# Attention's V tile at 17 columns a head, and its ones rows filled by a DMA

## The diff under test

`vv` has 17 columns a head in place of 32, and the zero fill is gone. As the 15 other partitions of each head's group in bank 6 are no longer written by the products, VectorE clears the bank once before the first one. The ones rows of `k6` are written by a DMA that SyncE issues behind the stage's 13 small loads; its source is `ones16`, which GpSimd now fills first.

```diff
-        vv = sb("vv", [P, NT, NH, 2 * DH], F32)
+        vv = sb("vv", [P, NT, NH, DH + 1], F32)
...
             def _(sp):
                 for dst, src in loads:
                     sp.dma_start(dst, d[src]).then_inc(loaded, 16)
+                sp.wait_ge(v_set, 1)
+                sp.wait_ge(consts_set, 1)
+                sp.dma_start(k6[ROWS:ROWS + 3].rearrange("o i h (n p) -> o (i h n) p", p=P),
+                             ones16[0:3, None, :].to_broadcast([3, SLOTS * HG * TB, P])).then_inc(k_ones_set, 16)
+
...
             def _(pool):
-                pool.memset(vv[:], 0.0).then_inc(v_set, 1)
+                pool.memset(ones16[:], 1.0).then_inc(consts_set, 1)
+                pool.memset(vv[:, :, :, DH:DH + 1], 1.0).then_inc(v_set, 1)
                 pool.wait_ge(v_set, 1)
-                pool.memset(vv[:, :, :, DH:DH + 1], 1.0).then_inc(v_set, 1)
-                pool.wait_ge(v_set, 2)
-                pool.memset(k6[ROWS:ROWS + 3], 1.0).then_inc(k_ones_set, 1)
-                pool.wait_ge(k_ones_set, 1)
-                pool.memset(ones16[:], 1.0).then_inc(consts_set, 1)
                 pool.memset(so_far[:, 0], 0.0).then_inc(consts_set, 1)
...
-                    dve.wait_ge(v_set, 2)
+                    dve.wait_ge(v_set, 1)
...
                 split(NG - 1)
+                dve.wait_ge(v_kept, NG)
+                dve.memset(k.ps[6][:], 0.0).then_inc(pv_clear, 1)
...
-                        pe.wait_ge(k_ones_set, 1)
+                        pe.wait_ge(k_ones_set, 16)
...
+                    if g == 0 and kt == 0:
+                        pe.wait_ge(pv_clear, 1)
...
-                        last = pe.matmul(k.ps[6][32 * h:32 * h + 32, :], vv[:, TB * b + kt, hg * HG + h, :],
+                        last = pe.matmul(k.ps[6][32 * h:32 * h + DH + 1, :], vv[:, TB * b + kt, hg * HG + h, :],
```

More of the change, by code:

```diff
@@ L1204, in attend_and_route @@
         max_split, max_turned, max_out = sem("max_split"), sem("max_turned"), sem("max_out")
-        scored, exp_done, pv_done = sem("scored"), sem("exp_done"), sem("pv_done")
+        scored, exp_done, pv_done, pv_clear = sem("scored"), sem("exp_done"), sem("pv_done"), sem("pv_clear")
         mixed_kept, mixed_turned = sem("mixed_kept"), sem("mixed_turned")
```

## What the kernel has to compute

```python
x1 = layernorm(x, ln1_g, ln1_b)
q = (x1 @ wq).reshape(B, S, NH, dh)          # B, S, NH, dh = 4, 1024, 8, 16
k = (x1 @ wk).reshape(B, S, NH, dh)
v = (x1 @ wv).reshape(B, S, NH, dh)
scores = jnp.einsum('bqhd,bkhd->bhqk', q, k) * dh ** (-0.5)
p = jax.nn.softmax(scores, axis=-1)
attn_out = jnp.einsum('bhqk,bkhd->bqhd', p, v).reshape(B, S, H) @ wo
x = x + attn_out
...
```

## Baseline

| | before |
|---|---|
| median of 3 runs | 1248.28 us (1247.79 to 1257.44) |
| profiled execution: its own time | 1250.04 us |
| its span in the profile | 1248.2 us |
| mean granted TensorE clock | 0.886 of full |
| TensorE, VectorE, ScalarE, GpSimd busy | 924.1, 774.2, 569.1, 466.3 us |
| attention stage, first and last work | 461.6 us, about 1,000 us |
| 460 to 480 us: VectorE busy, GpSimd busy, TensorE and ScalarE busy | 18.27 us, 18.75 us, 0 us |
| GpSimd's memset of `ones16`, of the column of ones | 0.20 us, 0.53 us |
| the 13 small loads: issued, each landing after | 461.56 to 467.6 us, 1.8 to 2.1 us |
| one BATCH_NORM_STATS2 of 128 columns at 480 us | 0.28 us |

### One profiled run, no edit

How to read it: one execution, slowest core, us unless ns; L and a number is a source line. 1 busy time by engine, 2 the same in 40 slices (tenths; PEclk the granted TensorE clock), 3 DMA queues, 4 the chain that set the end, 5 groups by cost and what they waited for, 6 DMA issues and landing times. The chain is left out here.

```text
span 1248.2 us, 16968 instructions
## 1 busy us (share of the span) xinstructions
PE 924.1 (74%) x5279; PEld 545.0 (44%) x5279; DVE 774.2 (62%) x2222; ACT 569.1 (46%) x1005; POOL 466.3 (37%) x657
## 2 busy tenths in 40 slices
PE   2388504999388852619999999999999831999990
PEld 1254402867267751401333333323333221999980
DVE  3255784237876439419998888889888221544535
ACT  0335116014343104610666676666766810765653
POOL 6741241060365433530001243145125343455654
PEclk9999999589678875855999999999999965999995
DMA  2210006081000000690003223031200071898916
GB/s 56 53 37 1 0 0 238 1 339 70 1 1 1 1 14 1 139 215 2 2 2 53 31 39 64 1 58 32 35 2 10 10 307 36 293 336 277 299 27 204
DMA packets 64569, 102.59 MB, mean 82 GB/s; under 512 B 12551, under 2 KB 46199, under 8 KB 63444
## 3 DMA queue, kind: packets, MB, share of 16 engines
q1 hardware_dynamic: 55700, 90.77, 25.1%
q0 software_dynamic: 6656, 8.44, 2.4%
q10 hardware_dynamic: 2112, 2.10, 0.5%
HBM read 75.74 MB, written 30.80 MB: 85 GB/s over the span
## 5 line engine op out<-in xcount | busy, mean ns | idle before, releaser
L1463 DVE TENSOR_REDUCE att_maxes<-psum 128x1 f32<-128x512 f32 x512 | 325.5, 683 | 45.1 <-PE psum L1694 38.4
L1655 ACT ACTIVATE rt_arena<-psum 128x1024 f32<-128x1024 f32 x256 | 252.9, 1022 | 147.9 <-PE psum L1713 145.4
L1694 PE MATMUL psum<-rt_arena 96*128 96x512 bf16 x512 | 188.7, 404 | 19.8 <-DVE att_maxes L1463 10.1
L1713 PE MATMUL psum<-rt_arena 99*128 99x512 bf16 x512 | 153.2, 382 | 0.5 <-DMA rt_arena<-max_dram 0.2
L1726 PE MATMUL psum<-rt_arena,att_vv 128*32 128x512 f32 x1024 | 136.2, 604 | 0.6 <-ACT rt_arena L1655 0.6
L1694 PEld LDWEIGHTS psum<-rt_arena 96*128 96x128 bf16 x512 | 49.7, 97 | 194.7 <-DVE att_maxes L1463 143.8
L1991 ACT ACTIVATE moe_he<-psum,rt_b 128x256 f32<-128x256 f32 x256 | 102.0, 475 | 51.0 <-PE psum L2016 50.7
L1923 POOL DMA_INDIRECT y_dram<-moe_ye,moe_dest x80 | 77.9, 974 | 84.9 <-DVE moe_ye L1971 58.5
L1376 POOL TENSOR_SCALAR att_neg_max<-att_row_max 128x16 f32<-128x16 f32 x16 | 4.1, 258 | 221.7 <-DVE att_row_max L1470 221.7
L2016 PE MATMUL psum<-moe_xe_t,rt_arena 128*128 128x128 f32 (+1 forms) x512 | 81.4, 303 | 0.7 <-DVE moe_xe_t L1963 0.4
L2022 PE MATMUL psum<-rt_arena,moe_he 128*128 128x128 f32 x632 | 81.0, 275 | 1.0 <-ACT moe_he L1991 1.0
(11 more groups left out here) (301 smaller groups left out, 1686.5 us busy)
## 6 DMA issues: line engine op xcount, KB each, us to landing
rt_arena<-in_moe_w SPq DMA_DIRECT2D x64, 576.0 KB, 5.9
rt_arena<-terms_dram SPq DMA_DIRECT2D x96, 128.0 KB, 5.8
moe_xe<-buf_dram SPq DMA_DIRECT2D x64, 130.0 KB, 5.3
buf_dram<-xa SPq DMA_DIRECT2D x4, 2048.0 KB, 14.1
terms_dram<-att_terms SPq DMA_DIRECT2D x16, 384.0 KB, 4.7
ffn_tv_w<-in_tv_w SPq DMA_DIRECT2D x2, 2048.0 KB
y_dram<-xa SPq DMA_DIRECT2D x2, 2048.0 KB, 25.5
moe_y_got<-y_dram SPq DMA_DIRECT2D x4, 512.0 KB, 8.4
```

Source lines behind the costliest of these rows:

```text
L1463: dve.reduce_max(maxes[:, w % 2, i % MAXES:i % MAXES + 1], spare_bank(n)[:], AXX).then_inc(bank_freed, 1)
L1655: act.activation(probs[:, t % P_SLOTS, :], pair, ACT.Exp, scale=DH ** -0.5).then_inc(exp_done, 1)
L1694: pe.matmul(take_bank(n)[:], q6[0:ROWS, slot, h, qt * P:(qt + 1) * P], k6[0:ROWS, slot, h, half * GC:(half + 1) * GC], start=True, stop=Tr ...
L1713: last = pe.matmul(k.ps[t % 2 * 2 + j][:], k6[0:ROWS + 3, slot, h, kt * P:(kt + 1) * P], q6[0:ROWS + 3, slot, h, qh * GC:(qh + 1) * GC], s ...
```

## Measured

Run time went down by 1.2%.

| | before | after |
|---|---|---|
| median (lowest to highest) | 1250.63 us (1247.79 to 1257.44), 4 runs | 1235.64 us (1231.93 to 1239.12), 4 runs |
| ratio after / before | | 0.9884, 95% interval 0.9844 to 0.9924 |
| profiled execution: its own time, its span | 1250.04 us, 1248.2 us | 1232.74 us, 1230.9 us |
| mean granted TensorE clock | 0.886 | 0.894 |

The account below looks back on a forecast made before the run. The prediction took VectorE, held by GpSimd's long memsets at the attention stage's head, to bound ScalarE and TensorE. Savings of 4.8 and 9.7 us sum to 14.5 us; likeliest time 1234 us, range 1228 to 1242 us.

Parts of the forecast that it names:

- something that a long memset holds: Head of the attention stage: GpSimd's fills of 6.93 and 10.33 us make VectorE stand still through something both engines share.
- 4.8 + 9.7 = 14.5 us: Head of the attention stage: time VectorE saves on cast and statistics, plus on the TENSOR_SCALAR, once the long memsets go.
- The second term: First layer norm on VectorE: the TENSOR_SCALAR of 8 columns falls from 9.89 to about 0.2 us, 9.7 us less.
- The first: First layer norm on VectorE: cast and eight statistics need 2.5 us in place of 7.3 us, 4.8 us less.
- the forecast's 471 us: ScalarE's first normalisation, at 485.39 us before, would start near 471 us, just after the small loads land.
- What was said to cost nothing: Small loads land just before ScalarE starts; ones rows' DMA and PSUM clear fall into waits; products with V keep 136.2 us.
- The feared slower side: Products with V: worse overlap or slower weight loads, 50 ns on each of 1,024, some 1285 us; slower by over 1%: 0.07.
- the chain of ScalarE, GpSimd and DMA behind the norm: Attention stage after its head: this chain should only move earlier; no separate size given.
- The warning that TensorE's clock would blur the time: TensorE's clock may rise earlier or later after a shorter idle time; given as reason for the range 1228 to 1242 us.

## Review

### Why the prediction was right, and where its sum was off

**The outcome.** 1234 us was forecast, with a range of 1228 to 1242; 1235.64 us was measured against 1250.63 us before, ratio 0.9884 (0.9844 to 0.9924).

**The cause.** The forecast said that the long memsets of GpSimd stop VectorE and that the norm, ScalarE and TensorE wait behind it. That is the main cause of the gain, and it was shown: before, the norm's TENSOR_SCALAR of 8 columns took 9.89 us and ended with the memset; after it takes 0.17 us. With both memsets left where they were, and only VectorE's cast and TENSOR_SCALAR replaced by other forms, the kernel took 1231.8 us (ratio 0.9869, 0.9828 to 0.9911). With 13.6 of the 17.3 us of filling still on GpSimd but moved to a stretch where VectorE has nothing to do, it took 1230.96 us (0.9878, 0.9834 to 0.9923).

**What the two share.** The forecast had "something that a long memset holds". It also counted the eight statistics among what a memset stops. The runs narrow both: a cast and a TENSOR_SCALAR, each from one SBUF tensor to SBUF, stand until the memset ends. Statistics, and TENSOR_TENSOR and SCALAR_TENSOR_TENSOR with both inputs in SBUF, run beside it at 0.15 to 0.29 us each. The statistics of the kernel before took long only because they stood behind the cast: seven of the eight were under way beside it and are recorded as ended with it. The Trainium skill, "SBUF — State Buffer", section "Who interferes with whom", says that VectorE and GpSimd share one pair of SBUF ports, which copies, casts and TENSOR_SCALAR can take for two-port modes and which is then an exclusive lock, and that two SBUF inputs meet only GpSimd instructions that read. The traces agree with that in each of these forms, for a GpSimd that only writes: no run sets two SBUF inputs against a GpSimd instruction that reads. The ports themselves can't be seen in a trace.

**The sum, 4.8 + 9.7 = 14.5 us.** The second term, the TENSOR_SCALAR, was 9.89 - 0.17 = 9.7 us. The first was mis-sized: cast and statistics were put at 0.25 + 8 x 0.28 = 2.5 us one behind the other. But the eight statistics overlap, 1.64 us for all, and the first had begun 0.14 us after the cast. The aggregation began 1.9 us after the stage's start in place of 7.4 us, so the term was 5.5 us. With 5.5 the sum is 15.2 us, and ScalarE gained 15.2 us at its start in the profiles: it began 8.7 us after the stage's start, where the forecast's 471 us meant 9.4. The times of whole executions give 14.5 us with an interval of 5 us to either side, so they can't tell the two sums apart, and that they give 14.5, the forecast's own sum, is chance.

**The parts don't add.** With only the V tile's part of the change (17 columns, no zero fill) the kernel took 1240.45 us and ScalarE gained 6.9 us; with only the ones rows moved to the DMA it took 1240.35 us and ScalarE gained 9.6 us. That is 16.5 us against 15.2 for both, since all but 0.4 us of VectorE's 1.9 us up to the aggregation had run beside the zero fill and shows once both fills are gone.

**What was said to cost nothing.** The small loads landed 1.1 us before ScalarE began, so the head was still VectorE's. The DMA of the ones rows was issued at 460.05 us, over 100 us ahead of its first use, and the 0.48 us clear of PSUM fell into a wait that a DMA ends. The products with V took 136.6 us in place of 136.2: 17 columns starting 32 partitions apart still overlap four at a time. The feared slower side, 50 ns more on each, didn't come; a weight load took 96 ns (median) in place of 109.

**What follows, and the clock.** That the chain of ScalarE, GpSimd and DMA behind the norm would only move earlier held: the first row maximum came 14.3 us earlier from the stage's start. The warning that TensorE's clock would blur the time held too, but it was put on the shorter idle time of this stage. What the traces show is that it varies elsewhere as well. In a stretch of 130 us ahead of the stage, where the code is unchanged, the granted clock was 0.77 in one execution and 0.84 in the other, and the stage began 7.7 us earlier. Between the first row maximum and the last product with V the kernel after had 10.2 us at 1.2 GHz that the one before had not, and took 2.5 us longer there.

### What to carry to other kernels

A VectorE instruction that is far too long for its size and ends together with a GpSimd instruction is standing, not working, though the page counts it as busy: compare it with the next of its shape. Before removing the GpSimd work, see whether it can move to a stretch where VectorE waits, or whether the few VectorE instructions on the path can take a form with a second tensor or go to ScalarE; here each gave the same as removing it, within the intervals. Time such a change from the stage's own start, as the clock of the stages ahead can move single spans by more than half of the gain.

### What the runs showed of the hardware that was not expected

- Short memsets stop a cast too: in the kernel after, the cast ran from 453.93 us to 454.67, and the 0.55 us memset of the column of ones to 454.59. With only the V tile's part it ran from 454.76 to 455.35, and that memset to 455.27. Each time it ends 0.08 us behind the memset.
- A cast that stands doesn't get in between two memsets when GpSimd has no wait between them. With only the ones rows moved to the DMA, the cast began at 456.85 us beside the 0.21 us memset of `ones16`, before the zero fill began at 456.95, and still stood until the zero fill had ended at 463.88. With only the V tile's part GpSimd waits for a semaphore between the column of ones and the long fill, and the cast was through at 455.35 us, 0.02 us after that fill began.
- Instructions behind one that stands get under way, but none is recorded as ended before it. With only the ones rows moved, seven statistics of 0.28 us each began while the cast stood and ended with it at 463.96 us, and the eighth was through at 464.28 us. The one statistic that the kernel before has behind its TENSOR_SCALAR began at 469.69 us and ended with it at 479.50 us.
- GpSimd's long memsets took about 0.85 ns for an element of one partition: 8,192 f32 on 128 partitions 6.93 us, 3,840 f32 on 128 partitions 3.30 us, 12,288 bf16 on 3 partitions 10.33 us. Neither the bytes nor the number of partitions shows in that, though the two change together here. The column of ones, 256 single elements set apart from each other, took 0.53 to 0.55 us, 2.1 ns each.
